# Ten stages of a graph network on one core: ten blocks against three, with stage-ahead loads

## The edit

The hidden, edge 0 and node 0 stages share a first block, edge 1, node 1, edge 2 and attention a second, node 2, edge 3 and node 3 a third; two borders of blocks remain between them. Inside a block, an engine goes from its loop of one stage into that of the next after a wait on a semaphore of the stage before. The tiles that a stage needs early are laid elsewhere in memory than those of the stage before. A node stage loads its first 8 row tiles once the last sums of the edge stage are taken from PSUM, its table tiles once the last scatter-add has landed, and waits for the two kinds on separate semaphores, in every tile. Index tiles and edge vectors of an edge stage are loaded at the start of the stage before; its gathers wait until the node rows are stored. The attention stage's constants are set in edge 2, its first 4 tiles loaded near the end of it. The arithmetic stays as it was.

```diff
+def push_up(nc, ctx, tag, room):
+    ctx.enter_context(nc.sbuf_tensor(f"below_{tag}", [P, (nc.sbuf_top - nc.sbuf_base - room) // 64 * 16], F32))
...
+def edge_inputs(nc, ctx, sems, l, dram, sides):
...
+    def issue(sp):
+        if l > 1:
+            sp.dma_start(y3[:].rearrange("p n c -> p (n c)"), dram["ea3"]).then_inc(y_in, 16)
+        for i in range(R):
+            load(sp, i, i)
...
+def attention_inputs(nc, ctx, sems, dram, wt):
...
+    def set_constants(v):
+        for u in range(2):
+            v.memset(arow[u][:], 0.0).then_inc(blank, 1)
+            v.memset(top[u][:, :, H:H + 1], 1.0).then_inc(blank, 1)
...
 # edge 0, edge 1
             def load(i, r, k, parts):
+                if opening(i, R):
+                    return
...
+            if before is None:
+                early["issue"](sp)
             sp.wait_ge(zset, 1 + l)
...
         def _(v):
+            if before is not None:
+                v.wait_ge(*before["done"])
...
+        return {"sums": (sum_ok, NB), "added": (added, 16 * T * NB)}
...
 # node 0, node 1, node 3
-                sp.dma_start(xr[r][0:parts]..., rows_of(x, c, parts, XW)).then_inc(loaded[r], 16)
-                sp.dma_start(ar[r][0:parts]..., rows_of(agg, c, parts, 161)).then_inc(loaded[r], 16)
+                if not opening(c, RN):
+                    load_x(c, r, k, parts)
+                sp.dma_start(ar[r][0:parts]..., rows_of(agg, c, parts, 161)).then_inc(a_in[r], 16)
...
+            if issue is not None:
+                issue(sp)
+            sp.wait_ge(*before["sums"])
+            fence(sp)
+            for c in range(RN):
+                load_x(c, c, 0, P)
+            sp.wait_ge(*before["added"])
+            fence(sp)
             node_pipeline(sp, ((0, load), (8, store)))
...
 # GpSimd in node 0 and node 1; in node 3 VectorE waits for a_in
-                pool.wait_ge(loaded[r], 32 * (k + 1))
+                pool.wait_ge(x_in[r], 16 * (k + 1))
+                fence(pool)
+                pool.wait_ge(a_in[r], 16 * (k + 1))
                 fence(pool)
...
 # edge 2, edge 3
+            for stored, count in before["stored"]:
+                pool.wait_ge(stored, count)
+                fence(pool)
...
+                if isinstance(i, int) and i == NB - 5:
+                    for n in range(2):
+                        sp.wait_ge(kept[n], 16 * 2)
+                        fence(sp)
+                    attention["issue"](sp)
...
+            if l == 2:
+                attention["set_constants"](v)
...
 # build
-        hidden_phase(nc, dram, wt, agg[0], ylen)
-        edge_phase_01(nc, 0, xs[0], agg[0], dram, wt, agg[1])
-        node_phase_01(nc, 0, xs[0], agg[0], xs[1], wt, XW)
...
+        with ExitStack() as group:
+            sems = semaphores(nc, group, "first")
+            edge0 = edge_inputs(nc, group, sems, 0, dram, ("src",))
+            block = group.enter_context(nc.Block())
+            over = hidden_phase(nc, block, sems, dram, wt, agg[0], ylen, edge0["issue"])
+            over = edge_phase_01(nc, block, sems, edge0, 0, xs[0], agg[0], dram, wt, agg[1], over)
+            node_phase_0(nc, block, sems, 0, xs[0], agg[0], xs[1], wt, XW, over)
...
```

More of the change, by code:

```diff
@@ L124, in due, with semaphores @@
     return max(count, 0) if isinstance(count, int) else count
-def semaphores(nc, ctx, named):
+def semaphores(nc, ctx, part):
     made = []
@@ L133, in over, with stage, sem @@
         nc.all_engine_barrier()
-    def sem(n):
-        made.append(nc.alloc_semaphore(name=named(n)))
-        return made[-1]
-    ctx.callback(over)
-    return sem
+    def stage(tag):
+        def sem(n):
+            if n == "turn":
+                return turn
+            made.append(nc.alloc_semaphore(name=f"{n}_{tag}"))
+            return made[-1]
+        return sem
+    turn = nc.alloc_semaphore(name=f"turn_{part}")
+    made.append(turn)
+    ctx.callback(over)
+    return stage
@@ new lines, in push_up, with opening, load @@
+def push_up(nc, ctx, tag, room):
+    ctx.enter_context(nc.sbuf_tensor(f"below_{tag}", [P, (nc.sbuf_top - nc.sbuf_base - room) // 64 * 16], F32))
+def opening(i, ring):
+    return isinstance(i, int) and i < ring
+def edge_inputs(nc, ctx, sems, l, dram, sides):
+    sb = lambda n, s, d=F32: ctx.enter_context(nc.sbuf_tensor(f"{n}_{l}", s, d))
+    sem = sems(f"{l}")
+    gidx = [[sb(f"gidx{s}{r}", [P, T], U32) for r in range(R)] for s in range(len(sides))]
+    ea = [sb(f"ea{r}", [P, T, 4]) for r in range(R)] if l < 2 else None
+    y3 = sb("y3", [P, NBP * T, 3]) if l > 1 else None
+    loaded = [sem(f"loaded{r}") for r in range(R)]
+    y_in = sem("y_in") if l > 1 else None
+    def load(sp, i, r):
+        for s, side in enumerate(sides):
+            sp.dma_start(gidx[s][r][:], dram[side + "_g"][bass.ds(i, 1)].rearrange("a p t -> (a p) t")).then_inc(loaded[r], 16)
+        if l < 2:
+            sp.dma_start(ea[r][:], dram["ea4"][bass.ds(i, 1)].rearrange("a p t c -> (a p) t c")).then_inc(loaded[r], 16)
+    def issue(sp):
[3 more added lines that the diff above has]
+            load(sp, i, i)
+    return {"gidx": gidx, "ea": ea, "y3": y3, "loaded": loaded, "y_in": y_in, "load": load, "issue": issue}
@@ new lines, in attention_inputs, with load, issue @@
+def attention_inputs(nc, ctx, sems, dram, wt):
+    H = 8
+    sb = lambda n, s, d=F32: ctx.enter_context(nc.sbuf_tensor(f"{n}_a", s, d))
+    each = lambda count, f, n, *a: [f(f"{n}{q}", *a) for q in range(count)]
+    sem = sems("a")
+    tidx = each(R, sb, "tidx", [P, T], I32)
+    trow = each(R, sb, "trow", [P, B], I32)
+    att = each(R, sb, "att", [P, T, H])
+    ones = sb("ones", [P, P], BF16)
+    one = sb("one", [P, 1])
+    arow = each(2, sb, "arow", [P, H, B], BF16)
+    diag = sb("diag", [P, 4, P], BF16)
+    top = each(2, sb, "top", [P, T, H + 1])
+    loaded = each(R, sem, "loaded")
+    blank = sem("blank")
+    diag_ok = sem("diag_ok")
+    def load(sp, i, r):
+        sp.dma_start(att[r][:], dram["val"][bass.ds(i, 1), :, :, 160:168].rearrange("a p t c -> (a p) t c")).then_inc(loaded[r], 16)
+        sp.dma_start(tidx[r][:], dram["dst_t"][bass.ds(i, 1)].rearrange("a p t -> (a p) t")).then_inc(loaded[r], 16)
+        sp.dma_start(trow[r][:], dram["dst_r"][bass.ds(i, 1)].broadcast_to([P, B])).then_inc(loaded[r], 16)
+    def issue(sp):
+        for i in range(R):
+            load(sp, i, i)
+    def set_constants(v):
+        for u in range(2):
+            v.memset(arow[u][:], 0.0).then_inc(blank, 1)
+            v.memset(top[u][:, :, H:H + 1], 1.0).then_inc(blank, 1)
+        v.memset(ones[:], 0.0).then_inc(blank, 1)
+        v.memset(one[:], 1.0).then_inc(blank, 1)
+        v.wait_ge(blank, 6)
+        v.memset(ones[0:3], 1.0).then_inc(blank, 1)
+        v.tensor_scalar(diag[:], wt("ident").unsqueeze(1).to_broadcast([P, 4, P]), -1e28, None, ALU.mult).then_inc(diag_ok, 1)
+    return {"tidx": tidx, "trow": trow, "att": att, "ones": ones, "one": one, "arow": arow, "diag": diag, "top": top, "loaded": loaded,
+            "blank": blank, "diag_ok": diag_ok, "load": load, "issue": issue, "set_constants": set_constants}
@@ L184, in upto, with edge_phase_01 @@
     return min(count, most) if isinstance(count, int) else count
-def edge_phase_01(nc, l, x, agg, dram, wt, later):
+def edge_phase_01(nc, block, sems, early, l, x, agg, dram, wt, later, before=None):
     W = AW[l]
@@ L194, in edge_phase_01 @@
         ps = lambda n, s: ctx.enter_context(nc.psum_tensor(f"{n}_{l}", s, F32))
-        sem = semaphores(nc, ctx, lambda n: f"{n}_{l}")
-        gidx = [sb(f"gidx{r}", [P, T], U32) for r in range(R)]
+        sem = sems(f"{l}")
+        push_up(nc, ctx, f"{l}", 105600 if l == 0 else 97600)
+        gidx, ea, loaded = early["gidx"][0], early["ea"], early["loaded"]
+        same = [sb(f"same{u}", [P, T, B]) for u in range(2)]
         tidx = [sb(f"tidx{r}", [P, T], I32) for r in range(R)]
@@ L223, in edge_phase_01 @@
             first = [sb(f"first{r}", [P, T]) for r in range(R)]
+        cidx = [sb(f"cidx{r}", [P, T], U32) for r in range(R)]
+        summed = [sb(f"summed{u}", [P, T, W]) for u in range(2)]
+        zero = sb("zero", [P, ZS * AW[l + 1]])
         pt = ps("pt", [P, 2, B])
@@ L250, in edge_phase_01 @@
         idx_ok = sem("idx_ok")
-        idx_out = [sem(f"idx_out{r}") for r in range(R)]
-        ahead_ok = sem("ahead_ok")
-        first_ok = sem("first_ok")
+        if l == 0:
+            idx_out = [sem(f"idx_out{r}") for r in range(R)]
+            ahead_ok = sem("ahead_ok")
+            first_ok = sem("first_ok")
+        else:
+            cidx_in = [sem(f"cidx_in{r}") for r in range(R)]
         c_ps = sem("c_ps")
@@ L274, in load @@
                 fence(sp)
-                sp.dma_start(gidx[r][:], dram["src_g"][bass.ds(i, 1)].rearrange("a p t -> (a p) t")).then_inc(loaded[r], 16)
-                sp.dma_start(ea[r][:], dram["ea4"][bass.ds(i, 1)].rearrange("a p t c -> (a p) t c")).then_inc(loaded[r], 16)
+                early["load"](sp, i, r)
```

(112 more changed lines are left out.)

84 lines of the change are left out of this document (27 added, 57 removed).

## The program it belongs to

```python
xs, xv = f_s[edge_src], f_v[edge_src]               # gather
h = jax.nn.silu(edge_scalars @ fcW1 * (1.0 / np.sqrt(RAD)))
w = h @ fcW2 * (1.0 / np.sqrt(HID))
...
agg = jax.ops.segment_sum(edge_feat, edge_dst, num_segments=n)
...
return cos * sc + sin * conv

# the layers
x = _layernorm(x + _L0_gnn_ref(x, ...), axis=-1)    # hidden part aside: edge 0, node 0
x = _layernorm(x + _L1_gnn_ref(x, ...), axis=-1)    # edge 1, node 1
x = _layernorm(x + _L2_gnn_ref(x, ...), axis=-1)    # edge 2, attention, node 2
x = _layernorm(x + _L3_gnn_ref(x, ...), axis=-1)    # edge 3, node 3
```

## Baseline

| | before |
|---|---|
| time, median of 3 runs | 5967.41 us (5965.01 to 5969.28) |
| profiled execution, its own time / span | 5982.25 us / 5980.2 us |
| TensorE (PE) busy | 5114.8 us (86%) |
| VectorE (DVE) busy | 4250.9 us (71%) |
| GpSimd (POOL) busy | 3990.3 us (67%) |
| ScalarE (ACT) busy | 3126.6 us (52%) |
| moved by DMA | 836.61 MB, mean 140 GB/s |

### One profiled run, no edit

The page is one execution under the profiler, slowest core; times in us unless marked ns, Lnnn a source line. Parts: engine busy times, 40 slices in busy tenths (PEclk is TensorE's granted clock), DMA queues, the critical chain, the costliest instruction groups (busy, mean ns, idle before and its releaser), DMA issues. The chain is left out here.

```text
span 5980.2 us, 127047 instructions
## 1 busy us (share of the span) xinstructions
PE 5114.8 (86%) x29580; PEld 3940.7 (66%) x29580; DVE 4250.9 (71%) x14434; ACT 3126.6 (52%) x6748; POOL 3990.3 (67%) x4641
## 2 busy tenths in 40 slices
PE   8888887887999788699988888859999989999676
PEld 6555556774655588667766666648888867777565
DVE  3577666884554388778876777648888877777688
ACT  5333335763444266545544444337777754444688
POOL 8677776775888688877733554556666658887455
PEclk9888897777999899899997777779999999999899
DMA  8578776773666566455543333323333325554676
GB/s 319 140 120 118 115 112 202 214 215 92 134 126 133 137 226 226 160 152 168 168 145 79 91 89 87 82 75 112 114 109 112 113 89 86 87 86 71 222 256 214
DMA packets 547952, 836.61 MB, mean 140 GB/s; under 512 B 200219, under 2 KB 298611, under 8 KB 544435
## 3 DMA queue, kind: packets, MB, share of 16 engines
q1 hardware_dynamic: 397235, 666.53, 36.1%
q0 software_dynamic: 150528, 167.91, 17.2%
HBM read 463.62 MB, written 369.33 MB: 139 GB/s over the span
## 5 line engine op out<-in xcount | busy, mean ns | idle before, releaser
L340 POOL DMA_INDIRECT agg<-summed,cidx x392 | 634.7, 1619 | 217.5 <-issue 109.1
L1161 POOL DMA_INDIRECT xg<-x,gidx x588 | 606.3, 1031 | 219.1 <-issue 167.6
L423 DVE TENSOR_TENSOR pr<-pf,ws 128x512 f32<-128x512 f32 x196 | 135.4, 691 | 478.7 <-ACT ws L464 273.7
L1172 POOL DMA_INDIRECT agg<-summed,cidx x196 | 318.5, 1625 | 77.5 <-issue 57.3
L1821 POOL DMA_INDIRECT old_a<-agg,cidx_a x196 | 188.3, 960 | 259.1 <-DMA agg<-new_a,cidx_a 109.5
L1827 POOL DMA_INDIRECT agg<-new_a,cidx_a x196 | 194.2, 991 | 239.8 <-DVE new_a L1923 182.4
L1336 ACT ACTIVATE ob<-po 128x416 f32<-128x416 f32 (+1 forms) x392 | 197.8, 504 | 293.9 <-PE po L1413 158.2
L539 PEld LDWEIGHTS pc<-ob,same 128*128 128x128 f32 x1960 | 279.3, 194 | 85.5 <-issue 85.5
L539 PE MATMUL pc<-ob,same 128*128 128x161 f32 x1960 | 303.0, 310 | 7.6 <-ACT summed L477 7.6
L517 PE MATMUL ph<-hs,wsb 64*128 64x512 f32 x392 | 236.1, 684 | 85.1 <-ACT ws L464 82.4
L1399 PE MATMUL ph<-esT,wsb 128*128 128x512 f32 x588 | 303.4, 598 | 2.3 <-DMA trow<-in_src_r 2.3
(11 more groups left out here) (365 smaller groups left out, 17910.1 us busy)
## 6 DMA issues: line engine op xcount, KB each, us to landing
ar_n<-agg SPq DMA_DIRECT2D x194, 322.0 KB
agg<-zero SPq DMA_DIRECT2D x50, 768.0 KB
ar_n<-agg SPq DMA_DIRECT2D x97, 384.0 KB
agg<-zero SPq DMA_DIRECT2D x50, 704.0 KB
ar_n<-agg SPq DMA_DIRECT2D x97, 352.0 KB
agg<-zero_h SPq DMA_DIRECT2D x25, 1288.0 KB, 5.4
agg<-zero SPq DMA_DIRECT2D x50, 644.0 KB
x<-xn_n SPq DMA_DIRECT2D x97, 324.0 KB, 2.8
```

Source lines behind the costliest of these rows:

```text
L340: pool.indirect_dma_start(agg, bass.IndirectOffsetOnAxis(ap=cidx[r][:, t:t + 1], axis=0), summed[u][:, t, :], None, compute_op=ALU.add).th ...
L1161: pool.indirect_dma_start(xg[s][r][:, t, 0:XR], None, x, bass.IndirectOffsetOnAxis(ap=gidx[s][r][:, t:t + 1], axis=0)).then_inc(gathered[r ...
L1172: pool.indirect_dma_start(agg, bass.IndirectOffsetOnAxis(ap=cidx[r][:, t:t + 1], axis=0), summed[u][:, t, :], None, compute_op=ALU.add).th ...
```

## Measured

New time over old: 0.9948, so faster.

The changed kernel takes 5935.27 us (median of 5 runs, 5923.73 to 5938.19) against 5967.41 us (5953.64 to 5969.28, 5 runs beside it): the ratio is 0.9948, with a 95% interval of 0.9936 to 0.9961, so 23 to 38 us are gained. The profiled execution took 5937.92 us; that of the kernel before, at 5982.25 us, lies above all five of its runs, so the two profiles differ by more than the medians do.

The account below looks back on a forecast made before the run. It took idle engines at seven of nine stage borders, awaiting the next stage's first tiles, as the limit. Gains of 30, 14, 10 and 8 make 62 us, less 6 gives 56: 5911 us, between 5888 and 5938.

Parts of the forecast that it names:

- A separate wait for rows and for table in 294 node tiles: Node stages: this extra wait, with part of a head start lost near the DMA's limit, takes 6 us off the gain.
- The strongest way to a slower kernel: Node tiles: each of 294 extra waits on GpSimd or VectorE costs 0.30 us, 88 us, ending at 5993 us; slower: 0.06.
- Edge stages into node stages: Three borders: table load goes out 5 us earlier, rows already loaded, transposed and multiplied; 10 us each, 30 in all.
- the rows are already loaded: Edge into node borders: rows are loaded, transposed and multiplied before the table load; part of the 10 us each.
- Without the meetings, loads 5 us earlier: Edge into node borders: first table load some 3 us after the last scatter-add's issue ends, 5 us earlier than before.
- Edge 2 into attention: Border where VectorE idles 16.7 us: early constants and first tiles win 14, as copies still queue behind the last clears.
- Hidden into edge 0: Border where VectorE stands 15.46 us for a first gather needing nothing from hidden, issued behind GpSimd's work: 10 us gained.
- Node stages into edge stages: Two borders: 4.0 us of waiting for indices disappear, rows still stored first; 4 us each, 8 in all.
- The stage behind runs at its own rate: All seven borders: the following stage keeps its rate and carries its head start to its end; no size given.

## Looking back

### Why the prediction was right in its direction and too high in its gain

The change made the kernel 32 us faster by the medians (ratio 0.9948, interval 0.9936 to 0.9961), 5967.41 to 5935.27 us. The main cause: engines no longer meet at seven borders of stages and find their first data there, and these borders (from the last operation of one kind in a stage to the first of its kind in the next) took 339.2 us instead of 399.3 together, in one profiled execution each. With the blocks joined but nothing issued ahead, the seven took 361.9 us; so by these spans 37 of the 60 us come from the meetings and 23 from the loads and constants ahead. Such a sum can be off by some 7 us: with only the second wait put into the kernel before, which leaves the borders as they were built, it was 392.4 us, and measured from that the meetings bring 30. What kept 60 from becoming the gain is the second wait in each tile of three node stages, for the table apart from the rows: from their first to their last normalized tile these took 1273.9 us together instead of 1254.4. The forecast was 62 us won, 6 lost, 5911 us; the sum failed in what is lost, and 5935 us came 24 us above it. That the 62 came so close to 60 is in part luck: its terms missed by -5.4, +4.5, -2.0 and +1.0 us, and these largely cancel.

- **A separate wait for rows and for table in 294 node tiles, with part of a head start lost in stages near the DMA's limit: 6 us together. This is the term that was mis-sized.** The wait cost 16 to 23 us, by the medians and by the spans (first to last normalized tile). With rows and table on one semaphore again from the ninth tile on, and all else of the change kept, the node stages went back to 1255.7 us and the kernel to 0.9920 of before (0.9904 to 0.9937); with the second wait alone put into the kernel before, it became 1.0026 (1.0015 to 1.0037), 16.5 us slower. By the spans a tile lost 7.25/98 = 0.074 us in node 0, 0.051 in node 1, 0.075 in node 3.

  From the ninth tile on the wait is met already wherever the trace has the landing, by at least 14 us, and still costs. It stands on engines with little slack: before the change GpSimd was busy for 321 of 360 us in the middle of node 1 and VectorE for 304 of 340 us in node 3, and GpSimd in node 0 was busy or waited for its own results for 327 of 360 us. The idle time ahead of the first operation behind the wait rose from 0.037 to 0.131 us a tile in node 0 and from 0.028 to 0.077 in node 1, which is about the loss there. In node 3 it rose from 0.043 to 0.084, half of the loss; another 0.02 us lies in the third operation behind the wait (mean 569 ns instead of 552), and why that became longer stays open. The second half of the forecast's term, a head start lost to the DMA in these stages, did not show: with one wait per tile they kept their old spans though they began earlier. The Trainium skill, "Advanced Engine Details and Errata", section "Network/Comms", states that reading a semaphore's value from a sequencer takes 50 to 100 ns on TRN2. The 51 to 75 ns that a tile lost agree with it in size, and no run here shows which part of the wait takes them.
- **The strongest way to a slower kernel, each of the 294 extra waits costing the 0.30 us seen ahead of a scatter-add, 88 us:** the mechanism was real, its price about a quarter of that, 19.6 us by the spans of the changed kernel.
- **Edge stages into node stages, 10 us each, 30 in all:** 8.0, 4.2 and 12.3 us, 24.6 together. In node 0 the way from the last scatter-add to the first sum became 10.8 us shorter, as forecast; but the last group of scatter-adds itself started later. The step "the rows are already loaded" left out what loading them costs the stage before: eight loads of 322 KB (320 KB in node 3) ran beside the scatter-adds, whose last group came 12.4, 13.1 and 14.0 us after the one before it, where it had been 9.8, 9.9 and 10.0, and 9.8 to 10.3 us with the blocks joined but no rows loaded early. The Trainium skill, "DMA: Bandwidth & Descriptors", section "Issuing engines are not separate DMA queues", states that DMAs of different issuing engines run on the same 16 DMA engines and interleave. By that, SyncE's row loads and GpSimd's scatter-adds share engines, and the 2.5 to 4 us by which the last group came later agree with it; no run separates the DMA engines from the memory behind them.
- **Without the meetings, loads 5 us earlier:** right. In joined blocks with nothing ahead the first load followed the last scatter-add's issue by 2.0 us instead of 7.8 at edge 3 into node 3.
- **Edge 2 into attention, 14 us:** 18.5. VectorE went on at once, where 16.7 us had passed. For the copies between tiles that still queue behind the last clears the forecast left 2.7 us (16.7 - 14); the border shows no such loss. With the blocks joined and nothing issued ahead 9.4 us were won there: VectorE set the constants from 0.37 us after its last reduction on, while SyncE still waited for those clears.
- **Hidden into edge 0, 10 us:** 8.05 at the border, and 3.9 lost in hidden: the eight index and edge-vector loads go out ahead of hidden's own first load on SyncE's queue (20.56 us instead of 18.74), and hidden ended at 206.47 us instead of 202.55, while with nothing ahead it ended at 202.97. Some 4 net. That the early issue takes its place from the stage before was not in the forecast; how 1.8 us at the first load became 3.9 at the end no run shows.
- **Node stages into edge stages, 4 us each for the wait for indices:** 5.1 and 3.9, right.
- **"The stage behind runs at its own rate":** right for the stages whose waits did not change: edge 1 and 2, attention, node 2 and edge 3 kept their spans within 3.2 us.

### What to carry to other kernels

Meetings between stages are worth removing, here some 26 to 37 us at seven borders, but what replaces them must not stand in the loop: a semaphore that only the first tiles need should be waited for in the first tiles alone, and in later tiles both loads should count on one semaphore, which here turned 32 us of gain into some 48 (0.9948 to 0.9920). An early load is charged to the stage before it: ask what that stage's last transfers and first loads lose. Putting small loads behind that stage's first load, and not ahead of it, is the next thing to try; no run here did.

### What the runs showed of the hardware that was not expected

A second wait per tile whose data had landed at least 14 us earlier, wherever the trace shows the landing, cost 0.05 to 0.075 us of a tile on an engine with little slack, and 16 to 23 us over 294 tiles. On GpSimd the profile puts more than half of the idle time ahead of the first operation behind it (5.9 of 10.1 and 3.7 of 6.3 us) down to "issue", not to a wait. Eight row loads of 2.6 MB beside a group of four scatter-adds stretched the time to the next group from about 10 us to 12.4 to 14.0 us.
